# Causal mask of the transposed scores: from a TensorE matmul to a GpSimd selection

**Profile.** One profiled execution on the slowest core, in us unless ns is written; L12 is line 12 of the kernel. 1 busy time (PEld: TensorE's weight loads), 2 busy tenths in 40 slices (PEclk: granted clock), 3 DMA queues, 4 the chain that ended last, 5 costly groups with the idle time before them and its releaser, 6 DMA issues.

```text
span 422.1 us, 6259 instructions
## 1 busy us (share of the span) xinstructions
PE 358.8 (85%) x2308; PEld 182.3 (43%) x2308; DVE 225.9 (54%) x708; ACT 215.9 (51%) x447; POOL 22.4 (5%) x42
## 2 busy tenths in 40 slices
PE   4679699978975979999879886998987999899796
PEld 1454355533322444445444323473473343433464
DVE  5676256651408559477775203036177666761651
ACT  3324366578502476466555636618503687676421
POOL 2113000000300003000010001000100100000000
PEclk9788899999988689999998889999996599999689
DMA  7636200000630004300000000000300400000000
GB/s 211 163 96 232 76 2 3 3 2 1 137 88 0 3 8 138 83 3 3 1 3 2 3 0 0 2 0 0 90 23 3 109 8 4 1 3 0 2 25 25
DMA packets 15447, 16.44 MB, mean 39 GB/s; under 512 B 3661, under 2 KB 13810, under 8 KB 15418
## 3 DMA queue, kind: packets, MB, share of 16 engines
q1 hardware_dynamic: 11986, 12.30, 9.8%
q0 software_dynamic: 2208, 3.46, 3.5%
q10 hardware_dynamic: 1224, 0.30, 0.3%
HBM read 4.78 MB, written 0.52 MB: 13 GB/s over the span
## 4 chain that ended last, share of the span: by engine, by line
PE 60%; ACT 14%; DVE 12%; DMA 5%; issue 5%; ACTq 2%; SPq 1%
PE PS L980 10%; PE PS L957 8%; PE PS L923 6%; ACT PR L670 5%; DVE nmax L1274 5%; DMA QA<-nrows 4%; PE PS L1106 4%; PE PS L874 3%; PE PS L1124 3%; PE PS L1102 3%; PE PS L990 3%; PE PS L959 2%; PE PS L1178 2%; PE PS L888 2%; PE PS L878 2%
## 5 line engine op out<-in xcount | busy, mean ns | idle before, releaser
L1274 DVE TENSOR_REDUCE nmax<-PS 128x2 f32<-128x308 f32 (+4 forms) x256 | 113.5, 479 | 82.7 <-PE PS L927 40.8
L670 ACT ACTIVATE PR<-PS 128x512 f32<-128x512 f32 (+3 forms) x256 | 122.2, 516 | 65.5 <-PE PS L961 33.5
L957 PE MATMUL PS<-QA,KS 75*128 75x512 bf16 x192 | 64.4, 340 | 12.7 <-ACT PR L670 6.6
L923 PE MATMUL PS<-KS,QA 72*128 72x154 bf16 (+4 forms) x256 | 65.8, 285 | 10.7 <-DVE nmax L1274 7.4
L923 PEld LDWEIGHTS PS<-KS,QA 72*128 72x128 bf16 x256 | 26.4, 104 | 47.4 <-DVE nmax L1274 25.9
L980 PE MATMUL PS<-PR,V 128*9 128x512 f32 x256 | 35.2, 622 | 0.6 <-ACT PR L670 0.6
L957 PEld LDWEIGHTS PS<-QA,KS 75*128 75x128 bf16 x192 | 19.2, 100 | 33.9 <-ACT PR L670 20.1
L927 PE MATMUL PS<-causal_b,ident_b 128*128 128x128 bf16 x128 | 29.6, 233 | 0.0
L961 PE MATMUL PS<-causal_tb,ident_b 128*128 128x128 bf16 x128 | 28.6, 225 | 0.0
L660 ACT ACTIVATE O<-PS 128x512 f32<-128x512 f32 x24 | 14.3, 595 | 27.5 <-PE PS L980 27.3
L957 PE MATMUL PS<-QA,K 75*128 75x512 bf16 x64 | 26.6, 431 | 1.9 <-ACT PR L670 1.6
(11 more groups left out here) (164 smaller groups left out, 478.4 us busy)
## 6 DMA issues: line engine op xcount, KB each, us to landing
QA<-parts SPq DMA_DIRECT2D x36, 128.0 KB
wl<-in_late SPq DMA_DIRECT2D x4, 665.5 KB, 6.2
QA<-parts POOLq DMA_DIRECT2D x18, 128.0 KB, 4.5
KS<-parts SPq DMA_DIRECT2D x12, 128.0 KB
KS<-parts POOLq DMA_DIRECT2D x6, 128.0 KB, 6.0
cst<-in_consts SPq DMA_DIRECT2D x1, 552.0 KB, 5.4
X<-in_x SPq DMA_DIRECT2D x2, 256.0 KB, 4.6
out_x<-X SPq DMA_DIRECT2D x2, 256.0 KB, 2.3
```

Of the source, the lines that this page charges most:

```text
L670: nc.scalar.activation(PRv[0:rows, N % 2, hh, at:at + S - q0], bank(T_BANKS[tj % 2], rows, S - q0, q0), ACT.Exp).then_inc(probs, 1)
L923: last = mm(bank(bk, P, w, w * i), q, keys, start=True, stop=layer == CROSS1)
L957: last = mm(bank(bk, rows, S - q0, q0), keys, QAv[0:TOP, b, h, q0:S], start=True, stop=layer == CROSS1)
L1274: nc.vector.tensor_reduce(nmax[:, N % 2, at:at + len(ts)], PS[:, S_BANKS[sj % 3], 0:w * len(ts)].rearrange("p (t k) -> p t k", k=w), AX.X, ...
```

**Old kernel.**

| | before |
|---|---|
| profiled execution, time | 424.13 us |
| profiled execution, span | 422.1 us |
| PE busy | 358.8 us (85%), 2308 matmuls |
| DVE busy | 225.9 us (54%) |
| ACT busy | 215.9 us (51%) |
| POOL busy | 22.4 us (5%), 42 instructions |
| L961, mask on T (PE) | x128, 28.6 us, mean 225 ns |
| ACT's idle time that L961 ended | 33.5 us |

**Computes.**

```python
q = _rms(heads(wq), qn_w)
k = _rms(heads(wk), kn_w)
v = heads(wv)
scores = jnp.einsum('bhqd,bhkd->bhqk', q, k) * HD ** (-0.5)
causal = jnp.tril(jnp.ones((T, T), bool))
scores = jnp.where(causal[None, None], scores, -jnp.inf)
attn = jax.nn.softmax(scores, axis=-1)
ao = jnp.einsum('bhqk,bhkd->bhqd', attn, v).transpose(0, 2, 1, 3).reshape(B, T, C) @ wo.T
```

**Change tried.** GpSimd overwrites with zero the entries of the diagonal block where the key is after the query, for four heads at once, after the last head's exponential of that block. `pass_v` waits for it. The matmul that adds the mask to T goes, with its constant; the mask on S stays. GpSimd's transfers for the second batch's stacks are issued between the first item's selections and the others.

```diff
@@ gpsimd
-            for k in range(SP_SELF, SP_SELF + 2 * B):
+            def mask_diagonals(N):
+                for k, (j, rows, q0, at) in enumerate(t_jobs(SELF)):
+                    pool.wait_ge(probs, t_index(N, 3, k) + 1)
+                    block = PRv[:, N % 2, :, at:at + P]
+                    nc.gpsimd.affine_select(block, block, [[0, 4], [1, P]], ALU.is_ge, zero, base=0, channel_multiplier=-1)\
+                        .then_inc(diag_masked, 1)
+            for k in range(SP_SELF, SP_SELF + 2):
                 stack_dmas(pool, k, (2,))
+            zero = pool.to_reg(0.0)
+            mask_diagonals(ITEMS)
+            for k in range(SP_SELF + 2, SP_SELF + 2 * B):
+                stack_dmas(pool, k, (2,))
+            for N in range(ITEMS + 1, 2 * ITEMS):
+                mask_diagonals(N)
@@ t_job
-                last = mm(bank(bk, rows, S - q0, q0), keys, QAv[0:TOP, b, h, q0:S], start=True, stop=layer == CROSS1)
+                last = mm(bank(bk, rows, S - q0, q0), keys, QAv[0:TOP, b, h, q0:S], start=True, stop=layer != CROSS0)
...
-                if layer == SELF:
-                    last = mm(bank(bk, rows, P, q0), ident_b[:, :], causal_tb[:, :], start=False, stop=True)
@@ pass_v
+                if layer == SELF:
+                    pe.wait_ge(diag_masked, TB * (N - ITEMS) + j + 1)
@@ keys1, VectorE
-                nc.vector.tensor_copy(causal_tb[:, :], C("causal_t"))
```

More of the change, by code:

```diff
@@ L220, in build @@
         causal_b = sb("causal_b", [P, P], BF16)
-        causal_tb = sb("causal_tb", [P, P], BF16)
         spread_b = sb("spread_b", [3 * E1, 4 * P], BF16)
@@ L332, in build @@
         t_mm, probs = sem("t_mm"), sem("probs")
+        diag_masked = sem("diag_masked")
         pv_mm, o_ready = sem("pv_mm"), sem("o_ready")
```

**Outcome.** Faster: a run takes 1.0% less time than it did.

The changed kernel takes 423.52 us (median of 15 runs, 420.83 to 431.76), the kernel before 428.25 us (15 runs, 425.6 to 435.06). The ratio is 0.9896, with a 95% interval of 0.9859 to 0.9932: about 1 per cent faster. The ratio and its interval leave out the slow runs; the medians are of all runs.

What follows compares the result with a forecast made beforehand. TensorE was taken to set the pace in the middle of the self attention, VectorE and ScalarE having slack. The sum was 427.1 - 5 + 1, about 423 us; the forecast was 422.8 us, range 418 to 428.

Steps and rivals of the forecast that it cites:

- faster by over 1 per cent: Whole kernel: the likeliest of three outcomes, chance 0.49, against 0.38 for within 1 per cent and 0.13 for slower.
- 427.1 us before: Whole kernel: the starting time from which the forecast subtracted 5 us and to which it added 1 us.
- 5 us of TensorE's time: Self attention: the real gain from removing 128 mask matmuls, 60 to 70 per cent of 7.7 us of TensorE's stream.
- 1 us for selections that show at the stage's end: Last group of the self attention: no scores left to hide the selections, so they show, 1 us or so.
- its distance to the next start: Mask matmul on TensorE: costs about 0.06 us between starts, not its 222 ns row; 128 make 7.7 us.
- 60 to 70 per cent: Self attention: share of the removed 7.7 us that is real gain; exponentials or maxima turn part into idle time.
- 1.8 us of room: Group shown: from first block's exponential, near 206.08, to its product at 207.89; hides a selection of 0.6 to 1.4 us.
- The way to the other side: Self attention's eight groups: a selection takes 3 us, first products wait 1.2 us longer, 15 us lost against 5 gained: 437 us.

**Why the prediction was right, and where a term was off.**

The prediction was 422.8 us, 418 to 428, with faster by over 1 per cent the likeliest; measured were 423.52 us against 428.25, 0.9896 of before. Its sum was 427.1 us before, less 5 us of TensorE's time, plus 1 us for selections that show at the stage's end.

**The main cause: TensorE's stream, which sets the pace in the middle of the self attention, lost 128 matmuls; 16 of them were worth 0.61 us to a group of four heads.** With the matmul removed alone, no selections at all, the kernel took 423.85 us beside 428.11; with the selections added alone, 427.8. At the full granted clock a group, from ScalarE's copy of one group's output to the next, took 10.89 us before and 10.28 us after, 10.27 with the removal alone and 10.89 with the selections alone. With the mask issued twice on the row-wise scores and not at all on the transposed ones, so that the stream had its length again and the exponentials still started early, a group took 10.74 us: three quarters of the gain went with the stream. This is shown for the groups at the full clock only. Over the whole stage, from the last output copy of the first cross attention to the last of the self attention, the change made 122.84 us of 127.40, and that run, at 124.03 us, kept 3.37 of the 4.56 us: its extra matmuls lay in part in an earlier stretch, which was no longer for them (43.27 us, 43.77 before), and its last group ran at a granted clock of 1.00 against 0.80 before (7.01 us, 8.70 before). How the gain is spread outside the groups at the full clock stays open.

**The price of one matmul was its distance to the next start, not its row.** The profile lists 222 ns for the mask matmul, 128 of which would be 28 us. The distance between starts was 0.06 us in the trace before. The prediction took that distance, so 7.7 us in all. TensorE's busy time in a group fell by 0.84 us for 16 matmuls, 52 ns each, and over the whole stage by 7.13 us. The Trainium skill, in "TensorE: Matmul & The Clock Gate", section "Wait — 56ns, not 53.3ns?", gives 55.6 ns between the starts of back-to-back matmuls of 128 columns at 2.4 GHz; by that, the distance read from the trace agrees.

**Only part of the removed time is gained.** The prediction took 60 to 70 per cent, about 5 us, because ScalarE and VectorE end some of the waits. It was 0.61 of 0.84 us, 73 per cent of the busy time removed. Over the whole stage it was 4.56 of 7.13 us, 64 per cent, but 1.69 us of that came in the last group, where both kernels issue the same 43 matmuls and the granted clock was 1.00 in place of 0.80; the removal alone left that group at 8.70 us, as before. So part of the total that agrees with the forecast's 5 us came in a way that the prediction did not have; whether the change brings that higher clock, one trace of each kernel can't show. In the groups at the full clock the rest is new idle time on TensorE. Its waits over two groups at the full clock, changed kernel (engine, tile and line, what it waited for: us in total, times, longest):

```profile
PE PS L973 <- ACT PR L686: 0.6, 3, 0.2
PE PS L973 <- DMA QA<-nrows: 0.2, 1, 0.2
```

In the same two groups of the kernel before, that view lists no wait of TensorE's matmuls. Now the matmul of the transposed scores (L973) waits at times for a bank that ScalarE has to empty: the engine that was next in line shows itself.

**The selections were hidden, as forecast.** The prediction bounded one at 0.6 to 1.4 us and found 1.8 us of room between the first of the last head's exponentials and the product that needs its block. A selection took 0.65 us; the first of a group's four ended about 1 us ahead of the product, and a group with all four took 10.28 us against 10.27 without any.

**The term that was off: 1 us for the last group.** The prediction added it because no scores are left there to hide the selections. No such cost showed: the last stretch between two of ScalarE's output copies took 8.70 us before and, with the selections added alone and the granted clock at 0.80 in both, 8.65. In the changed kernel's timeline of that group (start, length, engine, line, operation, idle time before it and what ended it):

```profile
243.06 2.40 POOL L587 TENSOR_SCALAR_AFFINE_SELECT PR<-PR 128x512 f32<-128x512 f32 x4 [8.02 <-ACT PR L686]
...
244.56 1.05 PE L996 MATMUL PS<-PR,VS 128*9 128x512 f32 x8 [0.90 <-ACT O L676]
...
246.99 0.83 PE L996 MATMUL PS<-PR,VS 128*9 128x384 f32 x8
```

and in that of the kernel before:

```profile
246.72 1.39 PE L980 MATMUL PS<-PR,VS 128*9 128x512 f32 x8 [0.95 <-ACT O L660]
```

The first product waits for ScalarE's copy of the group before, 0.90 us now and 0.95 us then; the first selection is over by 243.7 us. The second product comes at 246.99 us, behind the transposes of the group before and the experts' first matmuls, and all four selections are done by 245.46. The prediction had looked at what was missing from the slots there and not at what else waited in them. That its starting point of 427.1 us was low by 1 us (428.25 over more runs) made up for it, which is luck.

**The way to the other side did not come:** a selection of 3 us would have delayed every group's first product; it took 0.65 us, about a fifth of that.

**What a single trace hid.** The profiled runs of the two kernels differ by only 0.6 us in span, because the same instructions after the self attention took longer in the changed kernel's run. From ScalarE's copy of the last group's output to the end it was 167.4 us before and 170.6 changed. Part of it shows in the granted clock: one stretch of the second cross attention took 49.58 us at a mean of 0.93, against 47.34 us at 1.00, the full level of 2.4 GHz. With the selections added alone, and TensorE's instructions as before, that last part took 170.7 us too; the trace of the kernel before had the shortest of the five traces. The change is not shown to cause it, and with one trace of each it can't be shown that it does not.

**What to carry to other kernels.**

Price a small matmul by the distance to the next start on the engine that sets the pace, and expect to lose part of it to the engine next in line; here a group at the full clock gained 0.61 us of 0.84. Work moved to an idle engine is free if it fits between the producer's end and the consumer's start in the consumer's own order of work: read that gap from the timeline, at the ends of the stage as well as in its middle. In a kernel whose runs differ by 1 to 2 per cent, the distance between repeated events at the same clock repeats to 0.01 or 0.02 us, where the whole time with ten runs could not settle 0.5 per cent. But it speaks for the stretches at that clock alone: before multiplying it by the number of groups, add up the stage, and compare the granted clock of each part.

**What the runs showed that was not expected.**

- A selection on GpSimd of 4 x 128 floats on each of 128 partitions took 653 ns on average, a quarter more than a memset of 512 floats (523 ns on 64 partitions in the same trace), and half of an add of two such tiles (1,267 ns). The Trainium skill, in "GPSIMD Engine Reference", section "Elementwise — side-by-side cycle accounting", gives 1.03 cycles an element for the bodies that it calls k ≤ 2, and about 1.8 as the best case of a tight unrolled loop (769 ns for 512 elements). By the first figure and the section's 1.2 GHz, 512 elements would take 439 ns, an estimate; the selection lies between the two.
- The last group of the self attention, with the same 43 matmuls in every trace, took 8.65 to 8.70 us at a granted clock of 0.80 (three traces) and 7.01 us at 1.00 (two traces).
- The time from ScalarE's last output copy in the self attention to the end, the same instructions in each, varied from 167.4 to 171.6 us over the five traces, as much as the change is worth.
